# Attention of an adaptive-norm transformer block: queries and keys in two float16 parts, a two-step root, a reordered bridge and loop, and wider filler products

**Profiler page.** One profiled execution on the slowest core, in us unless ns is written; L12 is line 12 of the kernel. 1 busy time (PEld: TensorE's weight loads), 2 busy tenths in 40 slices (PEclk: granted clock), 3 DMA queues, 4 the chain that ended last, 5 costly groups with the idle time before them and its releaser, 6 DMA issues. The chain is left out here.

```text
span 490.3 us, 10014 instructions
## 1 busy us (share of the span) xinstructions
PE 457.1 (93%) x3466; PEld 349.2 (71%) x3466; DVE 334.5 (68%) x790; ACT 258.9 (53%) x358; POOL 199.1 (41%) x235
## 2 busy tenths in 40 slices
PE   7978989998999999999999799999989999999992
PEld 7373343454535445345899799989979999999992
DVE  3597786499767976768898768557437585665542
ACT  3237878767776788677452245344226353524230
POOL 4142033013100200004235667566756666676755
PEclk8899999999999999999999899999999999999998
DMA  8601203901010100223334547757537556565443
GB/s 258 225 1 45 87 2 30 128 16 43 2 45 1 44 1 11 79 87 111 109 127 114 128 92 171 198 111 192 89 68 177 131 128 158 117 119 111 78 77 45
DMA packets 30785, 46.01 MB, mean 94 GB/s; under 512 B 3588, under 2 KB 22276, under 8 KB 30728
## 3 DMA queue, kind: packets, MB, share of 16 engines
q0 software_dynamic: 11936, 22.50, 25.9%
q1 hardware_dynamic: 18792, 22.77, 14.1%
HBM read 34.44 MB, written 12.93 MB: 97 GB/s over the span
## 5 line engine op out<-in xcount | busy, mean ns | idle before, releaser
L645 ACT ACTIVATE probs<-psS 128x1024 f32<-128x1024 f32 x128 | 123.1, 1028 | 21.4 <-PE psS L1487 21.1
L1730 PE MATMUL psS<-hs_hi,w_hi 128*128 128x256 f32 x400 | 113.1, 283 | 3.0 <-issue 2.3
L1730 PE MATMUL psS<-hs_lo,w_hi 128*128 128x256 f32 x400 | 112.4, 281 | 0.0
L1730 PE MATMUL psS<-hs_hi,w_lo 128*128 128x256 f32 x400 | 112.3, 281 | 0.0
L506 POOL DMA_INDIRECT out<-y_sel,idx_out x44 | 76.7, 1744 | 35.8 <-DVE y_sel L1293 22.7
L1730 PEld LDWEIGHTS psS<-hs_hi,w_hi 128*128 128x128 f32 x400 | 75.3, 188 | 4.1 <-issue 4.1
L1730 PEld LDWEIGHTS psS<-hs_lo,w_hi 128*128 128x128 f32 x400 | 75.3, 188 | 0.0
L1730 PEld LDWEIGHTS psS<-hs_hi,w_lo 128*128 128x128 f32 x400 | 75.3, 188 | 0.0
L492 POOL DMA_INDIRECT h_sel<-h_rows,idx_in x50 | 55.8, 1115 | 43.7 <-DVE sel L1259 19.3
L1594 PE MATMUL psY<-probs,v_aug 128*32 128x512 f32 x512 | 68.2, 605 | 0.0
L697 ACT ACTIVATE silu_g<-psS 128x512 f32<-128x512 f32 x50 | 29.8, 598 | 59.2 <-PE psS L1730 58.8
(11 more groups left out here) (224 smaller groups left out, 736.7 us busy)
## 6 DMA issues: line engine op xcount, KB each, us to landing
w_in<-gateT SPq DMA_DIRECT2D x8, 512.0 KB, 4.8
w_in<-upT SPq DMA_DIRECT2D x8, 512.0 KB, 4.5
w_in<-downT SPq DMA_DIRECT2D x8, 512.0 KB, 4.7
h_rows<-h_nat SPq DMA_DIRECT2D x4, 528.0 KB, 3.1
x_all<-x SPq DMA_DIRECT2D x4, 512.0 KB, 5.2
h_rows<-mod_table POOLq DMA_DIRECT2D x4, 512.0 KB, 15.0
out<-x_all SPq DMA_DIRECT2D x4, 512.0 KB, 2.9
mod_rows<-mod_table SPq DMA_DIRECT2D x3, 512.0 KB, 5.7
```

What stands on the lines that cost most here:

```text
L645: act.activation(probs[:, gk % 4, 2 * pair:2 * pair + 2, :], psS[:, pair, :, :], ACT.Exp, scale=ATT_SCALE).then_inc(probs_done, 1)
L1730: mm = pe.matmul(ps[:, i * SW:(i + 1) * SW], w, v[:, k, :], start=at == 0, stop=at == 3 * KC - 1)
```

**Starting point.**

- median of 3 runs: 490.3 us (489.61 to 491.2)
- profiled execution: 491.9 us, span 490.3 us
- PE busy: 457.1 us (93%)
- DVE busy: 334.5 us (68%)
- ACT busy: 258.9 us (53%), 123.1 us of it exponentials, 1028 ns each
- POOL busy: 199.1 us (41%)
- granted PE clock, 0 to 12 us and 12 to 24 us: 0.87 and 0.84
- granted PE clock, 24 to 250 us: 1.00
- first score product: 35.9 us
- first product of an expert: 229.0 us
- PE idle from 300 us on: "issue": 2.3 us, once

**Computes.**

```python
mod = (silu(c) @ wmod).reshape(4, 6, 1, -1)          # shifts, scales, gates
h = layernorm(x) * (1 + ca) + sa
q, k, v = heads(h @ Wq.T), heads(h @ Wk.T), heads(h @ Wv.T)
q, k = rms_norm(q), rms_norm(k)                       # a reciprocal root per head
attn = softmax(q @ k.T * 16 ** -0.5)                  # 512 x 512 for each head
y = attn @ v
vn = v / maximum(norm(v), 1e-12)                      # the same roots
y = y - sum(y * vn) * vn
x = x + ga * (y @ Wo.T)
h = layernorm(x) * (1 + cb) + sb
w = top_p_weights(softmax(h @ router.T), 0.9)         # which experts take a token
for e in range(8):
    out += ((silu(h @ gate[e].T) * (h @ up[e].T)) @ down[e].T) * w[:, e:e+1]
x = x + gb * out
```

**Modification.** q and k are scaled by 4096 and stored as two float16 parts where they were two float32r parts; the exponential's scale takes the square of that out. Their turning is a product with a float16 identity instead of a float32 transpose, and the score products have float16 operands. The roots take two steps (one of second order, one of third order with a factor of 0.375 that is multiplied in later) where they took three. The copy of v into the weighing tile goes from DVE to ACT, and for the first two tiles of the prologue the doubling of parts goes from POOL to ACT. The filler products become float16 identity products of 512 columns. In the bridge the lists of the two early experts are taken one by one, and the first gathered item is turned in unit 14 of the last batch instead of after it; some DVE and ACT steps of the first items change places. In the loop the turns beyond the third item of an expert are run in another order.

```diff
+        ident_h = sb("ident_h", [P, P], F16)
-        parted = heads_only.enter_context(nc.sbuf_tensor("parted", [P, TT, HG, PARTS, D], F32))
+        parted = heads_only.enter_context(nc.sbuf_tensor("parted", [P, TT, HG, PARTS, D], F16))
-        qT = att("qT", [P, 2, PAIRS, N], F32R)
-        kT = att("kT", [P, 2, GP, N], F32R)
+        qT = att("qT", [P, 2, PAIRS, N], F16)
+        kT = att("kT", [P, 2, GP, N], F16)
...
@@ loop over items of an expert
-                    first = eng.value_load(meta[0:1, 3, e:e + 1], ...)
-                    with eng.Fori(a, end) as i:
-                        with eng.If(n + i > end + a - 1):
-                            body(e, False, first + i)
+                    turns = end - a
+                    with eng.register() as item:
+                        eng.reg_mov(item, before + a)
+                        with eng.Fori(0, turns) as i:
+                            with eng.If(n > (i + turns - 3) % turns + a):
+                                body(e, False, eng.snap(item, ...))
+                                eng.reg_add(item, item, 1)
...
@@ POOL, prologue
-            for tt in range(TT):
+            for tt in (2, 3):
                 double_parts(0, tt)
@@ ACT, prologue
+            for tt in range(2):
+                q, k = parted[:, tt, 0:H, :, :], parted[:, tt, H:HG, :, :]
+                act.wait_ge(lo_done, tt + 1 + 1)
+                act.copy(q[:, :, 1:3, :], q[:, :, 0:4:3, :]).then_inc(parts0_done, 1)
+                act.copy(k[:, :, 1, :], k[:, :, 3, :]).then_inc(parts0_done, 1)
+                act.copy(k[:, :, 2, :], k[:, :, 0, :]).then_inc(parts0_done, 1)
+            take_v(0, range(TT))
@@ ACT, attention
+            def take_v(n, tiles):
+                for tt in tiles:
+                    act.wait_ge(qkv_sb, n * TT + tt + 1)
+                    ...
+                    act.copy(v_aug[:, n % 2, tt, :, 0:D], qkv[:, tt, HG * D:].rearrange(...)).then_inc(v_copied, 1)
-                                   scale=ATT_SCALE).then_inc(probs_done, 1)
+                                   scale=ATT_SCALE / QK_UNIT ** 2).then_inc(probs_done, 1)
                     elif gk == 3:
                         take_qkv(b + 1, (0, 1))
+                        take_v(b + 1, (0, 1))
                     elif gk == 4:
                         take_qkv(b + 1, (2, 3))
+                        take_v(b + 1, (2, 3))
@@ DVE
-                for step in range(3):
-                    dve.tensor_tensor(t, y, y, ALU.mult)
-                    dve.scalar_tensor_tensor(out=t, in0=t, scalar=-0.5, in1=z, op0=ALU.mult, op1=ALU.mult)
-                    dve.scalar_tensor_tensor(out=y, in0=t, scalar=1.5, in1=y, op0=ALU.add, op1=ALU.mult)
+                dve.tensor_tensor(t, y, y, ALU.mult)
+                dve.scalar_tensor_tensor(out=t, in0=t, scalar=-0.5, in1=z, op0=ALU.mult, op1=ALU.mult)
+                dve.scalar_tensor_tensor(out=y, in0=t, scalar=1.5, in1=y, op0=ALU.add, op1=ALU.mult)
+                dve.tensor_tensor(t, y, y, ALU.mult)
+                dve.tensor_tensor(t, t, z, ALU.mult)
+                dve.scalar_tensor_tensor(out=t, in0=t, scalar=-10.0 / 3.0, in1=t, op0=ALU.add, op1=ALU.mult)
+                dve.scalar_tensor_tensor(out=y, in0=t, scalar=5.0, in1=y, op0=ALU.add, op1=ALU.mult)
-                dve.tensor_copy(v_aug[:, parity, tt, :, 0:D], v).then_inc(v_done, 1)
-                dve.tensor_copy(hi.bitcast(F32R), qk).then_inc(hi_done, 1)
+                dve.tensor_copy(hi, qk).then_inc(hi_done, 1)
-                dve.tensor_tensor(lo.bitcast(F32R), qk, hi, ALU.subtract).then_inc(lo_done, 1)
+                dve.tensor_tensor(lo, qk, hi, ALU.subtract).then_inc(lo_done, 1)
...
@@ PE
             def stay_awake(count, bank=psS[:, 1, 1, :]):
                 for n in range(count):
-                    pe.transpose(bank[:, (n % 4) * P:(n % 4 + 1) * P], ident[:, :], ident[:, :])
+                    pe.matmul(bank.rearrange("p (n q) -> p n q", q=P), ident_h[:, :],
+                              ident_h[:, :].rearrange("p (o q) -> p o q", o=1).broadcast_to([P, 512 // P, P]), start=True, stop=True)
-            stay_awake(28)
+            stay_awake(12)
...
             mm.then_inc(modc_ps, 1)
+            stay_awake(4)
...
             turn_x(0, True)
-            stay_awake(4)
+            stay_awake(3)
...
-            stay_awake(18)
-            for cols in (P, 2 * P - 12, 2 * P):
-                for _ in range(4):
-                    pe.matmul(psS[:, 1, 1, 0:cols], kT[:, 1, 0, 0:P], kT[:, 1, 0, 0:cols], start=True, stop=True)
+            stay_awake(15)
...
@@ turn_q, and the same in turn_k
-                        mm = pe.transpose(q_ps(n, tt, half)[:, r * P:(r + 1) * P],
-                                          parted[:, tt, at:at + 2, :, :].rearrange("p j s d -> p (j s d)"), ident[:, :])
+                        mm = pe.matmul(q_ps(n, tt, half)[:, r * P:(r + 1) * P],
+                                       parted[:, tt, at:at + 2, :, :].rearrange("p j s d -> p (j s d)"), ident_h[:, :],
+                                       start=True, stop=True)
...
@@ last batch
-                    else:
-                        pe.wait_ge(listed0, 1)
-                        turn(0)
+                    elif gk == 11:
+                        list_early(0)
+                    elif gk == 14:
+                        pe.wait_ge(listed0, 1)
+                        turn(0)
+                    weigh_values(LAST, parity, gk)
...
```

More of the change, by code:

```diff
@@ L53, in adaln_block @@
     YROWS = 32
+    ROOT = 0.375
+    QK_UNIT = 4096.0
     S = 2
@@ L273, in down_rows, with early_list_ps @@
             return (psY, psM)[j][:, 1, 0:C] if last else psY[:, 0, j * C:(j + 1) * C]
+        def early_list_ps(e):
+            return psM[:, 0, 256 + e * SLOTS0:256 + (e + 1) * SLOTS0]
         def list_ps(e):
@@ L295, in last_others @@
                     end = TSLOTS // S
-                    first = eng.value_load(meta[0:1, 3, e:e + 1], min_val=EARLY + a + 1 - end, max_val=EARLY + ITEMS)
-                    with eng.Fori(a, end) as i:
-                        with eng.If(n + i > end + a - 1):
-                            body(e, False, first + i)
+                    turns = end - a
[3 more added lines that the diff above has]
+                            with eng.If(n > (i + turns - 3) % turns + a):
+                                body(e, False, eng.snap(item, min_val=EARLY + a, max_val=EARLY + ITEMS))
+                                eng.reg_add(item, item, 1)
                 body(e, True, before)
@@ L518, in _ @@
             gather(1)
+            pool.wait_ge(listed0, EXPERTS0)
             read_list(2)
@@ L588, in take_qkv @@
                         act.wait_ge(lo_done, n * TT + 1)
-                        act.wait_ge(v_done, 2 * n * TT + 1)
+                        act.wait_ge(v_done, n * TT + 1)
                     act.copy(qkv[:, tt, :], psM[:, tt % 2, 0:QKV]).then_inc(qkv_sb, 1)
+            def take_v(n, tiles):
+                for tt in tiles:
+                    act.wait_ge(qkv_sb, n * TT + tt + 1)
+                    if tt == 0:
+                        act.wait_ge(v_ones, 1)
+                        if n >= 2:
+                            act.wait_ge(pv_done, (n - 1) * TT * G + 4)
+                    act.copy(v_aug[:, n % 2, tt, :, 0:D], qkv[:, tt, HG * D:].rearrange("p (h d) -> p h d", d=D)).then_inc(v_copied, 1)
             def order_weights():
@@ L785, in _ @@
                 dve.sem_inc(freed, n)
+            dve.wait_ge(ident_done, 1)
+            dve.tensor_copy(ident_h[:, :], ident[:, :]).then_inc(ident_h_done, 1)
             dve.wait_ge(silu_step, 1)
@@ L833, in reciprocal_roots @@
                            newton[:, :])
-                at = b * 13 + 2
+                at = b * 11 + 2
                 dve.wait_ge(newton_step, at)
@@ L839, in reciprocal_roots @@
                                   ALU.add).then_inc(newton_step, 1)
-                for step in range(3):
[L841 to L847, removed]
+                dve.wait_ge(newton_step, at + 2)
+                dve.tensor_tensor(t, y, y, ALU.mult).then_inc(newton_step, 1)
+                dve.wait_ge(newton_step, at + 3)
+                dve.scalar_tensor_tensor(out=t, in0=t, scalar=-0.5, in1=z, op0=ALU.mult, op1=ALU.mult).then_inc(newton_step, 1)
+                dve.wait_ge(newton_step, at + 4)
+                dve.scalar_tensor_tensor(out=y, in0=t, scalar=1.5, in1=y, op0=ALU.add, op1=ALU.mult).then_inc(newton_step, 1)
+                dve.wait_ge(newton_step, at + 5)
+                dve.tensor_tensor(t, y, y, ALU.mult).then_inc(newton_step, 1)
+                dve.wait_ge(newton_step, at + 6)
+                dve.tensor_tensor(t, t, z, ALU.mult).then_inc(newton_step, 1)
+                dve.wait_ge(newton_step, at + 7)
+                dve.scalar_tensor_tensor(out=t, in0=t, scalar=-10.0 / 3.0, in1=t, op0=ALU.add, op1=ALU.mult).then_inc(newton_step, 1)
+                dve.wait_ge(newton_step, at + 8)
```

(42 more changed lines are left out.)

45 lines of the change are left out of this document (21 added, 24 removed).

**Estimate beforehand.** PE was taken to set the attention loop's pace. Scores 9 and turns 7 less 3 us (loop 13), prologue 1 plus 1.5, bridge 1 and expert loop 0.5 summed to -17 us: 473 us, range 464 to 482.

**After the run.** The edit saved 2.4% of the run time.

The changed kernel takes 478.25 us (median; 476.83 to 479.02) beside 489.96 us for the kernel before on the same chip: a ratio of 0.9755, 95% interval 0.9722 to 0.9788, faster by 11.7 us.

| from the trace, us | before | after | difference |
|---|---|---|---|
| start to first score product (prologue) | 35.91 | 32.74 | -3.17 |
| first score to first expert product (loop) | 193.06 | 183.81 | -9.25 |
| first expert product to the end (expert stage) | 261.33 | 260.55 | -0.78 |

A forecast was written before the change was run, and what follows sets the result against it.

The forecast's parts named there:

- PE is busy 42 of 44 us, so what PE saves the loop saves: Attention loop: PE sets the pace, busy 42.37 of 44 us, ACT only 31.61; PE's work between units delays the next scores.
- The loop's sum: Attention loop: 9 us from scores and 7 from turns, less 3 us back, a gain of 13 us.
- Four scores 0.2 us cheaper, 45 units: 9 us: Attention loop: light float16 weight loads take four scores from 0.66 to 0.45 us, counting in some 45 of 64 units.
- Turns at 70 ns instead of 135, 7 us: Attention loop: 96 turns of q took 13.0 us; at about 70 ns they and those of k give back 7 us.
- Copies of v in ACT's order and units bound by ACT: 3 us back: Attention loop: v copies move into ACT's order and some units become bound by ACT, a loss of 3 us.
- Roots counted in the prologue only: Prologue: the shorter root, together with the parts split between ACT and POOL, saves 1.5 us.
- Prologue 2.5 us: Prologue: denser fillers may save 1 us through the clock, shorter root and parts split between ACT and POOL 1.5 us more.
- Bridge 1 us, loop of experts 0.5 us: Bridge, first item turned before the last unit ends: may give 1 us; loop of experts: 0.5 us.
- The way to be slower: Last batch: first item's turn waits for the gather; thinner PE work lowers the loop's clock: 494 us; chance of slower 0.04.

**Why the prediction was right in direction and range, and which of its terms were wrong.**

It forecast 473 us (464 to 482); the kernel took 478.25 us, down from 489.96. The direction, the place (most of it in the attention loop) and the range held. The sum of 17 us was 5 us too large, and nearly all of that lies in the loop, because a premise was only partly true: that PE sets the pace in every unit between two batches. That the miss was not larger is partly luck, as the loop's sum below shows.

**The main cause.** The attention loop became 9.25 us shorter, 193.06 to 183.81 us from the first score product to the first product of an expert. Four parts of the change account for it, and they add up almost exactly. First, PE's products on q and k are shorter in float16. Put alone into the kernel before, the float16 parts took the loop to 188.18 us (-4.9) and the kernel to 486.5 us; taken back out of the changed kernel, the scores cost the loop 2.84 us and the turns 2.5. Second, DVE's chain from the squares to the split parts is shorter: with the old three-step roots put back into the changed kernel each of the first three batches was 0.6 us longer (loop 185.64 us), just what the two more DVE instructions of that form take: 1.8 us. Third, with the copies of v put back on DVE the units of a batch that the copies touch were 0.3 to 0.4 us longer together, about 1.1 us for three batches. Fourth, the last batch and the first items of the experts overlap better: from the last batch's first value product to the first expert product it was 42.53 us before, 42.08 with the float16 parts alone and 40.59 after, 1.5 us by this part. The sum is 4.9 + 1.8 + 1.1 + 1.5 = 9.3 us. The fourth was read from the traces, and was not undone by itself.

**The premise "PE is busy 42 of 44 us, so what PE saves the loop saves".** This is the step that failed. In the whole run the score products' busy time went from 51.6 to 43.8 us, that of the turns of q in the loop from 13.0 to 7.4 and of the turns of k from 3.9 to 2.4: 14.9 us of PE's work. With the float16 parts alone 4.9 us of it came out in the loop; most of the rest became waiting, ahead of the turns (3.3 to 7.2 us), ahead of the turning of the weighed sums (1.2 to 3.4) and ahead of the scores (4.0 to 7.1). A busy share of 96% had hidden that some units of a batch end with a chain on another engine that was only just covered. One row of the kernel before had shown it at the very place:

```profile
110.75 1.07 PE L1461 MATMUL psM<-ident,parted 128*128 128x128 f32 x8 [0.41 <-DVE x_all L955]
```

Here PE starts to turn q, and the bracket says that it had stood idle 0.41 us for DVE. Work taken from PE in front of such a row buys a longer bracket, and not time: with the float16 parts alone the two waits of this kind went from 0.8 to 1.3 us together.

**The loop's sum.** The prediction had 16 us for the float16 parts, less 3 for the copies of v and for units that ACT would bind: 13 us. These parts gave 4.9 + 1.1 = 6.0 us. The shorter roots gave 1.8 us in the loop, which the prediction did not count there, and the overlap at the end 1.5 us where it had 1. So an error of 7 us was made smaller by 2.3 us of gains that were not foreseen, and that part is luck.

**Four scores 0.2 us cheaper, 45 units: 9 us.** Mis-sized twice. Measured, four scores take 0.53 us from start to start, where they took 0.66: 0.13 us less, and not 0.2. And with the scores put back to float32r in the changed kernel the loop grew by 2.84 us and not by 9: in the third batch about half of the units paid 0.1 us or a little more, and three got 0.1 to 0.2 us shorter. The weight loads did halve, from a median of 183 to 93 ns. The Trainium skill, page "TensorE: Matmul & The Clock Gate", section "Weight-path perf modes — Fast Weight Load (FWL) and DoubleRow", says that a load of 128 weights whose type is not FP32 is read in a faster way, about twice as fast as measured on trn2; the 183 and 93 ns of this trace agree. (The loads of the turns, from float32 to float16, went from 140 to 98 ns.) But 512 columns stream behind each load of the scores, and their number did not change.

**Turns at 70 ns instead of 135, 7 us.** The size of the work was right: 77 ns by busy time, 7.1 us saved in all (5.6 for q and 1.5 for k, whose turns the prediction had read from no row). The effect was not: with float32 turns put back the changed kernel's loop was 2.5 us longer. In the second and third batch five units that turn q or k paid 1.2 us together, and the unit between them, which turns k and then waits for DVE's copy of the sums, got 0.57 us shorter.

**Copies of v in ACT's order and units bound by ACT: 3 us back.** The sign was wrong for the copies, the mechanism half right. Two of the four copies of a batch fall into ACT's wait for the projection and cost nothing. The other two stand ahead of exponentials and make one unit 0.28 us longer (2.80 instead of 2.52 us with the copies on DVE), 0.8 us for three batches. But DVE, which has no such room at that place, is relieved of 0.7 us a batch, so the move gains. That units become bound by ACT was right in kind: PE's waits for exponentials ahead of the scores went from 4.2 to 7.5 us in total (36 to 215 us).

**Roots counted in the prologue only.** With the old roots put back the first score came 0.84 us later; 0.36 of it was there already when the projections ended, so the shorter root is worth about 0.5 us in the prologue. That it counts again, with 0.6 us, in each of three batches was missed: 1.8 us.

**Prologue 2.5 us.** Measured 3.17, but not by the terms that were named. Up to the end of the second eight projections 1.22 us came out. The first eight took 2.95 us instead of 4.29, as less of the low clock fell on them; putting their 4.29 us down to the clock was right, for in three profiles in which the clock was full there they took 2.82. But with the old fillers put back the first score came at 32.64 us, no later than the 32.74 of the changed kernel, so a gain from the wider fillers is not shown. From there to the first score 1.95 us came out. Of that, putting back the old roots cost 0.48 us, the copies of v on DVE 0.46 and the float32 turns 0.84. If these add up, some 0.2 us is left for the split of parts between ACT and POOL, which was not undone by itself.

**Bridge 1 us, loop of experts 0.5 us.** The bridge gave 1.5 us by the distances above (42.08 to 40.59). For the loop of experts a gain is not shown. The expert stage took 260.55 us where it had taken 261.33, and kernels with the same new expert stage took 258.4 to 260.6. From 290 to 470 us PE's longest stop went from 2.3 us to 1.1, but its waits there sum to 3.5 us before and 3.4 after. The rows for the stops without a known cause, of before and of after (us in total, times, longest):

```profile
PE psS L1730 <- issue: 2.3, 1, 2.3
```

```profile
PE psS L1781 <- issue: 1.5, 2, 1.1
```

**The way to be slower** that was named had two parts. The turn of the first gathered item inside the last batch, which was to wait for the gather, began at 213.38 us with no wait ahead of it. A lower clock in the loop because PE has less to do did not come in the profile of the changed kernel: the loop ran at a granted clock of 1.00, with PE 92% busy from 128 to 172 us. It did come with the copies of v put back on DVE, twice in the loop, as the last section tells.

**What to carry to other kernels.**

Before counting a saving on the busiest engine, go through one period of the loop step by step and mark each step by what released it: a saving counts in full only up to the next wait for another engine, and a bracket of 0.4 us ahead of one instruction says that savings in front of it will be lost in part: here 4.9 us came out of 14.9 us of saved work. The same list says where a small thing on a half-busy engine is worth its full length: two instructions of 0.29 us, in the chain that ends a unit, came back one for one. Moving work to an engine is judged by the place in its order where it lands, and not by that engine's total: two copies that fell into a wait of ACT cost nothing, and two of the same size in front of exponentials cost their full 0.28 us.

**What was not expected of the hardware.**

The granted clock of PE fell to its lower level (1.2 GHz) for short stretches, at places that differed from profile to profile. In the eight kernels that were profiled there are eight such stretches between 24 and 470 us, and seven of them began in, or within 1.6 us after, a wait of PE of 1.5 to 2.6 us. Four of these waits were for DVE and two for a gather; one shows no cause. Here is one for DVE, with the copies of v put back there: the clock fell at 112.5 us, and eight value products took 1.92 us where they take 1.06:

```profile
111.31 0.66 PE L1564 MATMUL psM<-ident,yT 128*128 128x128 f32 x4 [1.66 <-DVE yT L955]
...
112.43 1.92 PE L1642 MATMUL psY<-probs,v_aug 128*32 128x512 f32 x8
```

That unit took 3.66 us where the changed kernel's took 2.21. The same wait of 1.66 us in the next batch, ahead of 161.38 us, passed without a fall, and so did waits of 2.1 to 2.2 us in the expert stage of four profiles; these rows show falls behind waits, and not a rule. The eighth stretch had no such wait ahead of it. It fell at 208.5 us into the last batch of the changed kernel with the old prologue fillers put back, behind 24 products of four columns each; the same products passed without a fall in the other kernels. That batch has the same instructions as in the changed kernel, and took 41.18 us from its first to its last value product, where the changed kernel and three others with this same last batch had 39.59 to 39.61: 1.6 us for this stretch. Its windows and those of the changed kernel:

```profile
180.00:210.00 30.00, 28.08 (x215) 12.59 (x219) 21.82 (x67) 22.88 (x26) 3.11 (x3) 0.97 0.23 75
210.00:240.00 30.00, 28.21 (x208) 21.92 (x201) 26.71 (x63) 16.05 (x23) 7.60 (x11) 0.97 0.28 87
```

```profile
180.00:210.00 30.00, 28.09 (x221) 12.52 (x219) 21.83 (x67) 22.92 (x26) 3.03 (x3) 1.00 0.24 75
210.00:240.00 30.00, 28.39 (x218) 23.23 (x214) 27.82 (x64) 16.98 (x25) 9.39 (x11) 1.00 0.33 98
```

So total times of one kernel scatter by some 4 us here (the changed kernel with the scores in float32r took 478.67 us at a mean clock of 0.997 and 481.7 to 482.6 us at 0.985 to 0.990), and effects of 1 us were read from the lengths of single units at a clock of 1.00 and not from totals.
